# Masking half of the causal scores after the exponential, on GpSimd, with the products with v one slot later

## The chip, the core and the metric

One core of a Trainium2 chip runs the whole program. Its engines are TensorE (PE in the profile, its weight loads PEld), VectorE (DVE), ScalarE (ACT), GpSimd (POOL) and SyncE (SP, which here only starts transfers). The metric is the time of one execution in microseconds on the device. Several executions are timed and their median is given; one more is profiled.

## What is computed

Four residual layers over 16 batches of 256 tokens with 128 features: attention, a routed feed-forward with 8 experts, causal attention, a feed-forward with 2 experts and a shared part. The change lies in the causal attention, 16 heads of 8 features:

```
x = x + _layernorm(_L0_attn_ref(_layernorm(x, axis=-1), ...), axis=-1)
x = x + _layernorm(_L0_ffn_ref(_layernorm(x, axis=-1), ...), axis=-1)
x = x + _layernorm(_L1_attn_ref(_layernorm(x, axis=-1), L1_attn_W, L1_attn_b), axis=-1)
x = x + _layernorm(_L1_ffn_ref(_layernorm(x, axis=-1), ...), axis=-1)

def _L1_attn_ref(x, W, b):
    qkv = jnp.einsum('btc,oc->bto', x, W) + b
    ...
    att = jnp.einsum('bhtd,bhsd->bhts', q, k) / math.sqrt(D)
    att = jnp.where(jnp.tril(jnp.ones((T, T), dtype=bool)), att, -jnp.inf)
    att = jax.nn.softmax(att, axis=-1)
    y = jnp.einsum('bhts,bhsd->bhtd', att, v)
    return y.transpose(0, 2, 1, 3).reshape(B, T, C)
```

## The kernel before

Both attentions are written by one class, `Attention`, and one loop, `run_attention`; the second has `causal` set. A batch passes through the loop in stages, so one iteration works on five batches at once: the first layer norm of one (`prepare`), projection to q and k and their split into three bfloat16 parts of another (`project`), scores for finding row maxima (`find_max`, then `fold_max`), transposed scores, exponentials and products with v (`attend`), and the last half of the output and the second layer norm (`finish`). Iterations are numbered by the batch that they attend to, from -4 to 16; 2 to 9 run in a hardware loop.

An iteration has twelve slots in the causal attention. Each engine runs its own hand-written order through them, and semaphores join the engines; nothing is reordered. In a slot TensorE does one unit of transposed scores (`scores_T`), then whatever else is due there, then one unit of scores for the maxima (`scores`), then a pair of products with v (`p_v`). The units of transposed scores of a batch are, for each quarter of four heads: two units of two heads for the first tile of 128 keys (kt 0, all 256 queries), and one unit of four heads for the second tile (kt 1, only queries 128 to 255). Both kinds have a 128x128 diagonal part to mask. Slots 2, 5, 8 and 11 hold the kt 1 units.

The mask is a product: before the scores, TensorE writes `mask_k` (-1e30 above the diagonal) through an identity into the bank (line 1574), and the scores are added to it (line 1577). ScalarE turns a bank into probabilities (`exp`, line 976), in float32, in a ring of four tiles `probs` that lies in the tile `stage`. `p_v` (line 1592) multiplies them with v, kt 0 and kt 1 of a quarter one behind the other; `pv_slot` says in which slot: two slots after the exponential of kt 1. The two products of quarters 0 and 1 are copied from their bank by ScalarE (`o_out`, line 983), transposed by TensorE (`o_transpose`, line 1602) and normalised by VectorE (`o_norm`, lines 1180 and 1184), and so are those of quarters 2 and 3, in the next iteration (`finish`).

The maxima take another way: VectorE reduces the score banks (`row_max`, line 1164), GpSimd splits the maxima into parts (`split_max`, lines 790 to 796), TensorE transposes them in slot 9 (`max_transpose`, line 1518), ScalarE copies them to `mT` (`max_out`, line 937), and SyncE starts a transfer of mT into the rows of `q_stack` that shift the scores. The first transposed scores of the next batch wait for it (`sig.shifted`).

GpSimd's order in an iteration is `split_low` of q and k (lines 777 to 781, released by ScalarE's `split_hi`, line 959), `split_max`, `pre_norm` (765 to 770) and `post_norm` (803 to 812). In iterations -3, -1, 1, 3, 5, 7 and 9 a block of results of the routed layer is normalised too: `route_post` (748) before split_max, `route_add` (757) before pre_norm, and on VectorE the three steps of `RESULT_SLOTS`. Ahead of iterations 15 and 16 GpSimd, VectorE and TensorE get work of the last feed-forward stage (`neighbours`): `ff_norm` (882 to 886) ahead of iteration 15, `ff_copies` (891, 893) ahead of iteration 16 on GpSimd, `ff_route` on VectorE between them. The feed-forward stage begins on TensorE with three transposes (line 1750) and its first products (line 1758).

## Time and profile before

| | us |
|---|---|
| median of 3 runs | 951.9 |
| lowest and highest | 950.71 to 953.99 |
| profiled execution | 953.97 |
| its span, from first to last instruction | 952.2 |

| engine | busy, share of the span |
|---|---|
| TensorE | 815.1 us, 86% |
| VectorE | 541.5 us, 57% |
| ScalarE | 472.5 us, 50% |
| GpSimd | 450.8 us, 47% |

The stages lie one behind the other: the first attention to about 325 us, the routed layer to about 470, the second attention to about 763, and the last feed-forward stage to the end. Times within the trace are counted from the span's start. A line of the trace is a group of instructions in a row from one line of the kernel; a matmul's end is modelled, so that a row of TensorE may reach a little into the next.

### The profile page before, as it was taken

To read this page: it belongs to the slowest core of one execution; us is meant where nothing else is said; L and a number is where in the kernel's file an instruction comes from. 1 tells how busy PE (TensorE), PEld (TensorE's weight loads), DVE (VectorE), ACT (ScalarE), POOL (GpSimd) and SP (SyncE) were. 2 spreads that over 40 slices of the span, in tenths; PEclk is the share of its full clock that TensorE was granted. 3 is DMA by queue.
4 is the path that set the end of the run, shared out by engine and by line. 5 is a ranking of instruction groups with operands and counts; after the bars stand their busy time and mean duration, and the time that the engine had idled before them with its cause. 6 is when DMAs were issued, how large, how long until landed. Compare 5 with 4: busy or idle time off the path is not lost.

```text
span 952.2 us, 21718 instructions
## 1 busy us (share of the span) xinstructions
PE 815.1 (86%) x7074; PEld 581.3 (61%) x7074; DVE 541.5 (57%) x1599; ACT 472.5 (50%) x958; POOL 450.8 (47%) x646
## 2 busy tenths in 40 slices
PE   3799999999988428888348999999999899999995
PEld 2366666666646317777225676667676577777774
DVE  2667787878787372333326767786866522333221
ACT  2167777777756203333112565656565644444442
POOL 4335454545423306777443556565643444444440
PEclk8589999999999757999756999999999999999998
DMA  3454454544312025777643333323332000000000
GB/s 98 136 138 123 131 140 121 147 120 127 96 38 68 13 100 191 277 293 272 195 110 118 89 115 89 116 87 114 88 116 70 3 1 13 11 11 12 11 11 23
DMA packets 70857, 95.96 MB, mean 101 GB/s; under 512 B 8067, under 2 KB 58531, under 8 KB 66179
## 3 DMA queue, kind: packets, MB, share of 16 engines
q1 hardware_dynamic: 68291, 89.95, 30.7%
q0 software_dynamic: 2496, 5.12, 2.1%
q8 instruction: 39, 0.64, 0.3%
q14 instruction: 31, 0.25, 0.1%
HBM read 51.74 MB, written 19.33 MB: 75 GB/s over the span
## 4 chain that ended last, share of the span: by engine, by line
PE 53%; DMA 13%; DVE 11%; POOL 9%; issue 8%; SPq 3%; ACT 3%; DVEq 0%; POOLq 0%; ACTq 0%
PE banks L1767 8%; PE banks L1758 8%; PE banks L1592 8%; PE banks L1557 7%; PE banks L1577 6%; DMA q_stack<-qk_dram 5%; DMA q_stack<-mT 4%; DVE nmax L1164 3%; PE banks L1534 3%; POOL routed_y L850 3%; PE banks L1574 3%; POOL work L843 2%; DMA work<-routed_x,token 2%; PE banks L1554 2%; SPq L642 1%
## 5 line engine op out<-in xcount | busy, mean ns | idle before, releaser
L1164 DVE TENSOR_REDUCE nmax<-banks 128x2 f32<-128x512 f32 (+1 forms) x448 | 298.9, 685 | 131.8 <-PE banks L1557 127.5
L976 ACT ACTIVATE stage<-banks 128x512 f32<-128x512 f32 x448 | 260.4, 600 | 127.7 <-PE banks L1577 124.1
L1557 PE MATMUL banks<-k_stack,q_stack 72*128 72x256 bf16 (+1 forms) x1024 | 182.8, 273 | 15.9 <-DMA q_stack<-qk_dram 8.5
L1577 PE MATMUL banks<-q_stack,k_stack 75*128 75x256 bf16 (+1 forms) x1024 | 173.8, 263 | 4.4 <-DMA q_stack<-mT 2.3
L1557 PEld LDWEIGHTS banks<-k_stack,q_stack 72*128 72x128 bf16 x1024 | 92.3, 102 | 57.1 <-DVE nmax L1164 25.8
L1592 PE MATMUL banks<-stage,v 128*32 128x256 f32 (+1 forms) x2048 | 125.5, 363 | 1.4 <-ACT stage L976 1.4
L1767 PEld LDWEIGHTS banks<-late 128*128 128x128 f32 x768 | 98.9, 192 | 38.2 <-issue 38.2
L1577 PEld LDWEIGHTS banks<-q_stack,k_stack 75*128 75x128 bf16 x1024 | 89.7, 99 | 50.4 <-issue 24.5
L1071 ACT ACTIVATE late<-banks,late 128x512 f32<-128x512 f32 x96 | 66.0, 687 | 82.8 <-PE banks L1758 82.8
L777 POOL TENSOR_TENSOR work<-work 128x512 f32<-128x512 f32 x32 | 37.1, 1158 | 143.0 <-ACT work L959 143.0
L1767 PE MATMUL banks<-late 128*128 128x128 f32 x768 | 99.8, 275 | 0.0
L1758 PE MATMUL banks<-late 128*128 128x512 f32 x192 | 95.6, 593 | 0.0
L1592 PEld LDWEIGHTS banks<-stage,v 128*32 128x32 f32 x2048 | 53.9, 110 | 48.3 <-issue 15.8
L1554 PE MATMUL banks<-mask_q,ident_bf 128*128 128x256 bf16 (+1 forms) x192 | 62.5, 325 | 8.7 <-DVE nmax L1164 6.0
L1574 PE MATMUL banks<-mask_k,ident_bf 128*128 128x256 bf16 (+1 forms) x192 | 60.5, 315 | 3.6 <-DMA q_stack<-mT 2.8
L983 ACT ACTIVATE work<-banks 128x512 f32<-128x512 f32 x64 | 38.2, 597 | 48.2 <-PE banks L1592 48.1
L1433 DVE TENSOR_TENSOR late<-banks,late 128x512 f32<-128x512 f32 x8 | 5.5, 692 | 88.2 <-PE banks L1767 88.2
L1380 DVE TENSOR_SCALAR work<-banks,late 128x128 f32<-128x128 f32 x78 | 23.8, 348 | 55.8 <-PE banks L1692 53.1
L897 POOL TENSOR_TENSOR late<-late,neg_half 128x4 f32<-128x4 f32 x8 | 8.1, 1017 | 85.9 <-DVE late L1443 85.9
L803 POOL TENSOR_TENSOR post_rstd<-post_ve,neg_half 128x2 f32<-128x2 f32 x32 | 22.6, 707 | 55.1 <-DVE post_nmean L1212 55.1
L843 POOL DMA_INDIRECT work<-routed_x,token x39 | 37.9, 971 | 20.4 <-issue 11.3
L850 POOL DMA_INDIRECT routed_y<-stage,owner x39 | 38.5, 987 | 17.3 <-issue 9.5
(199 smaller groups left out, 1263.7 us busy)
## 6 DMA issues: line engine op xcount, KB each, us to landing
late<-late SPq DMA_DIRECT2D x39, 578.0 KB
k_stack<-qk_dram SPq DMA_DIRECT2D x96, 192.0 KB
q_stack<-qk_dram SPq DMA_DIRECT2D x96, 192.0 KB
qk_dram<-work SPq DMA_DIRECT2D x64, 192.0 KB, 2.3
late<-L_ffn_W SPq DMA_DIRECT2D x16, 256.0 KB, 6.4
late<-routed_y SPq DMA_DIRECT2D x8, 256.0 KB, 4.3
out<-x SPq DMA_DIRECT2D x7, 256.0 KB, 2.3
x<-L_attn_x SPq DMA_DIRECT2D x3, 512.0 KB, 7.7
```

What stands on the lines that cost most here:

```text
L843: pool.indirect_dma_start(s_x[:, ring, :], None, routed_x, bass.IndirectOffsetOnAxis(token[:, s:s + 1], 0))\
L850: pool.indirect_dma_start(routed_y, bass.IndirectOffsetOnAxis(owner[:, s:s + 1], 0), s_y[:, ring, :], None)\
L976: act.activation(probs[:, m % RING, j:j + heads, q0:SEQ], ps_st[:, a.bank(b, u, T_BANKS), 0:heads * (SEQ - q0)].rearrange("p (h q) -> p h ...
L1071: act.activation(f_h[:, u % 4, :], hidden_bank(u), ACT.Relu, bias=mb1[:, u // FC, u % FC:u % FC + 1])\
L1164: dve.tensor_reduce(nmax[:, b.pair, qt, h:h + heads], ps_s[:, a.bank(b, u, S_BANKS), :].rearrange("p (h k) -> p h k", h=heads), AX.X, ALU.max,
L1554: pe.matmul(bank[:, :, keys - P:keys], ident_bf[:], mask_q[:].unsqueeze(1).to_broadcast([P, heads, P]), start=True, stop=False, skip_group ...
L1557: last = pe.matmul(bank[:, h, :], q_stack[0:STACK, b.ring, h0 + h, qt * P:(qt + 1) * P], k_stack[0:STACK, b.ring, h0 + h, 0:keys], start=n ...
L1574: pe.matmul(bank[:, :, 0:P], ident_bf[:], mask_k[:].unsqueeze(1).to_broadcast([P, heads, P]), start=True, stop=False, skip_group_check=True)
L1577: last = pe.matmul(bank[:, h, :], k_stack[0:SHIFT + PARTS, b.ring, h0 + h, kt * P:(kt + 1) * P], q_stack[0:SHIFT + PARTS, b.ring, h0 + h, ...
L1592: last = pe.matmul(ps_o[VW * j:VW * (j + 1), quarter % 2, q0:SEQ], v[:, b.ring, kt, quarter * HPQ + j, :], probs[:, m % RING, j, q0:SEQ], ...
L1758: pe.matmul(hidden_bank(u), mw1[:, m, c * P:(c + 1) * P], f_xT[:, pair, m, :], start=True, stop=True)\
L1767: last = pe.matmul(y_bank(pair)[:, t, :], f_h[:, u % 4, t * P:(t + 1) * P], mw2[:, m, c, :], start=u == 0 and t == 0, stop=u == UNITS - 1, ...
```

## The change

The kt 1 units of the second attention lose their mask product. Their probabilities are computed unmasked, and GpSimd then sets the part above the diagonal to zero in place with one select over 128 partitions, four heads and 128 queries (`mask_late`), four times a batch. A new semaphore, `masked_late`, tells TensorE, whose kt 1 product with v waits for it and for the probabilities. All products with v of the second attention come one slot later, and with them the late copy and transpose (`o_late` 4 instead of 3). On VectorE the last step of a routed result goes from slot 6 to slot 8; on GpSimd `route_add` goes behind `pre_norm`. The wait for probabilities in `p_v`, in both attentions, now names the unit of its own tile.

```diff
-        self.pv_slot = [lasts[m + 1 - m % 2] + 2 for m in range(PVS)]
+        self.lasts = lasts
+        self.pv_slot = [lasts[m + 1 - m % 2] + (3 if causal else 2) for m in range(PVS)]
 
         if causal:
-            at = {"xn": 0, "qk": 2, "o_late": 3, "v": 6, "max": 9, "o_early": 10}
+            at = {"xn": 0, "qk": 2, "o_late": 4, "v": 6, "max": 9, "o_early": 10}
...
+                def mask_late(b, quarter):
+
+                    m = quarter * TPB + 1
+                    wait_alone(pool, sig.probs, a.through(b, a.lasts[m]), consts)
+                    p = probs[:, m % RING, :, P:SEQ]
+                    pool.affine_select(out=p, in_=p, compare_op=ALU.is_ge, fill=0.0, base=0, pattern=[[0, HPQ], [1, P]],
+                                       channel_multiplier=-1).then_inc(sig.masked_late, 1)
+
...
+                    if a.causal and finish:
+                        mask_late(finish, 3)
+                    if a.causal and attend:
+                        mask_late(attend, 0)
                     if project:
                         split_low(project)
...
                     if result is not None:
                         route_post(result[0])
+                    if a.causal and attend:
+                        mask_late(attend, 1)
                     if fold_max:
                         split_max(fold_max)
...
+                    if a.causal and attend:
+                        mask_late(attend, 2)
+                    if prepare:
+                        pre_norm(prepare)
                     if result is not None:
                         route_add(result[0])
-                    if prepare:
-                        pre_norm(prepare)
...
-                        if slot == 2 and finish:
+                        if slot == a.at["o_late"] - 1 and finish:
                             o_out(finish, 1)
...
-            RESULT_SLOTS = {2: route_post_stats, 3: route_post_moments, 6: route_post_norm}
+            RESULT_SLOTS = {2: route_post_stats, 3: route_post_moments, 8: route_post_norm}
...
-                    if a.causal:
+                    masked_here = a.causal and kt == 0
+                    if masked_here:
                         pe.matmul(bank[:, :, 0:P], ident_bf[:], mask_k[:].unsqueeze(1).to_broadcast([P, heads, P]),
                                   start=True, stop=False, skip_group_check=True)
...
-                    pe.wait_ge(sig.probs, a.through(b, a.pv_slot[m] - 2))
+                    pe.wait_ge(sig.probs, a.through(b, a.lasts[m]))
+                    if a.causal and kt:
+                        pe.wait_ge(sig.masked_late, b.x * QUARTERS + quarter + 1)
```

TensorE in the loop, slots 7 and 8, before: scores for the maxima of slot 7 (1554 mask, 1557), the products with v (1592), then slot 8 with its mask product (1574), transposed scores (1577) and scores for the maxima.

```order
L1554 MATMUL banks<-mask_q,ident_bf 128x512
L1557 MATMUL banks<-k_stack,q_stack 128x128 x4
L1586 REGISTER_ALU
L1592 MATMUL banks<-stage,v 32x256 x4
L1592 MATMUL banks<-stage,v 32x128 x4
L1574 MATMUL banks<-mask_k,ident_bf 128x512
L1577 MATMUL banks<-q_stack,k_stack 128x128 x4
L211 REGISTER_ALU
L1554 MATMUL banks<-mask_q,ident_bf 128x512
L1557 MATMUL banks<-k_stack,q_stack 128x128 x4
```

The same place now (1572 and 1575 are the scores for the maxima, 1596 the transposed scores, 1613 the products with v):

```order
L1572 MATMUL banks<-mask_q,ident_bf 128x512
L1575 MATMUL banks<-k_stack,q_stack 128x128 x4
L212 REGISTER_ALU
L1596 MATMUL banks<-q_stack,k_stack 128x128 x4
L212 REGISTER_ALU
L1572 MATMUL banks<-mask_q,ident_bf 128x512
L1575 MATMUL banks<-k_stack,q_stack 128x128 x4
L1613 MATMUL banks<-stage,v 32x256 x4
L1607 REGISTER_ALU
L1613 MATMUL banks<-stage,v 32x128 x4
```

The products with v have gone behind the scores of slot 8, whose 128x512 mask product is gone.

GpSimd in an iteration of the loop with results, before, from the end of split_low (781) through the power of the results (748) and split_max (790 to 796) to the addition (757):

```order
L781 TENSOR_TENSOR work<-work 128x2x256
L751 ISA
L748 ISA
L748 TENSOR_TENSOR r_rstd<-r_ve,neg_half 128x4
L216 ISA
L790 CAST nmax_parts<-nmax 128x2x16
L792 TENSOR_TENSOR nmax_rest<-nmax,nmax_parts 128x32
L794 CAST nmax_parts<-nmax_rest 128x2x16
L796 TENSOR_TENSOR nmax_parts<-nmax_rest,nmax_parts 128x2x16
L756 REGISTER_ALU
L757 ISA
L757 TENSOR_TENSOR x<-x,late 128x512
```

The same place now (750 is the power, 791 the select, 800 to 806 split_max):

```order
L753 ISA
L750 ISA
L750 TENSOR_TENSOR r_rstd<-r_ve,neg_half 128x4
L217 REGISTER_ALU
L791 AFFINE_SELECT stage<-stage 128x4x128
L217 ISA
L800 CAST nmax_parts<-nmax 128x2x16
L802 TENSOR_TENSOR nmax_rest<-nmax,nmax_parts 128x32
L804 CAST nmax_parts<-nmax_rest 128x2x16
L806 TENSOR_TENSOR nmax_parts<-nmax_rest,nmax_parts 128x2x16
L217 REGISTER_ALU
L791 AFFINE_SELECT stage<-stage 128x4x128
```

A select stands on either side of split_max, and the addition has left this place for the one behind pre_norm.

GpSimd at the end of the second attention, before: `ff_norm` (882 to 886), post_norm of batch 14, `ff_copies` (891, 893), post_norm of batch 15.

```order
L882 TENSOR_TENSOR late<-late,neg_half 128x4
L883 TENSOR_TENSOR xn<-x,late 128x512
L886 TENSOR_TENSOR xn<-xn,late 128x512
L803 TENSOR_TENSOR post_rstd<-post_ve,neg_half 128x2
L804 TENSOR_TENSOR o<-o,post_nmean 128x256
L808 TENSOR_TENSOR o<-o,post_rstd 128x256
L812 TENSOR_TENSOR x<-x,o 128x256
L891 TENSOR_TENSOR late<-xn,late 128x512
L893 TENSOR_TENSOR late<-xn,late 128x512
L803 TENSOR_TENSOR post_rstd<-post_ve,neg_half 128x2
```

The same place now (900 to 904 ff_norm, 813 to 822 post_norm, 909 and 911 ff_copies):

```order
L900 TENSOR_TENSOR late<-late,neg_half 128x4
L901 TENSOR_TENSOR xn<-x,late 128x512
L904 TENSOR_TENSOR xn<-xn,late 128x512
L791 AFFINE_SELECT stage<-stage 128x4x128 x4
L813 TENSOR_TENSOR post_rstd<-post_ve,neg_half 128x2
L814 TENSOR_TENSOR o<-o,post_nmean 128x256
L818 TENSOR_TENSOR o<-o,post_rstd 128x256
L822 TENSOR_TENSOR x<-x,o 128x256
L909 TENSOR_TENSOR late<-xn,late 128x512
L911 TENSOR_TENSOR late<-xn,late 128x512
L791 AFFINE_SELECT stage<-stage 128x4x128
```

Four selects, the last of batch 14 and three of batch 15, follow ff_norm, and the last of batch 15 follows ff_copies.

## Rows read from the trace of the kernel before

**Rows 1.** Windows: us, busy of each engine (instructions), PEclk, DMA share, GB/s

```profile
643.64:675.34 31.70, 30.65 (x346) 22.06 (x344) 23.87 (x72) 19.81 (x39) 18.86 (x31) 1.00 0.33 102
675.34:690.81 15.47, 15.37 (x174) 10.99 (x172) 10.88 (x30) 10.16 (x20) 9.11 (x17) 1.00 0.34 100
```

**Rows 2.** Timeline of TensorE in iteration 10: start us, us, what

```profile
675.34 0.27 PE L1574 MATMUL banks<-mask_k,ident_bf 128*128 128x256 bf16 x1
...
679.47 0.27 PE L1574 MATMUL banks<-mask_k,ident_bf 128*128 128x256 bf16 x1
...
684.88 0.86 PE L1592 MATMUL banks<-stage,v 128*32 128x256 f32 x16
685.66 0.39 PE L1574 MATMUL banks<-mask_k,ident_bf 128*128 128x512 bf16 x1
685.89 0.39 PE L1577 MATMUL banks<-q_stack,k_stack 75*128 75x128 bf16 x4
...
686.56 0.27 PE L1574 MATMUL banks<-mask_k,ident_bf 128*128 128x256 bf16 x1
```

**Rows 3.** Timeline of ScalarE, end of split_hi in iteration 9, slots 8 and 9 of 10

```profile
664.53 0.62 ACT L959 ACTIVATE work<-work 128x512 bf16<-128x512 f32 x1
...
685.80 0.60 ACT L983 ACTIVATE work<-banks 128x512 f32<-128x512 f32 x1 [0.66 <-PE banks L1592]
686.32 0.60 ACT L976 ACTIVATE stage<-banks 128x512 f32<-128x512 f32 x1
...
687.59 0.36 ACT L937 ACTIVATE mT<-banks 64x256 bf16<-64x256 f32 x1
```

**Rows 4.** Groups by form, GpSimd: busy us, mean ns of one, idle before

```profile
L779 POOL CAST work<-work 128x512 bf16<-128x512 f32 x32 | 19.5, 610 | 4.2
...
L858 POOL TENSOR_SCALAR_AFFINE_SELECT work<-work 128x256 bf16<-128x256 bf16 x2 | 1.2, 626 | 0.0
...
L728 POOL TENSOR_SCALAR_AFFINE_SELECT ident<-ident 128x128 f32<-128x128 f32 x1 | 0.3, 292 | 0.2 <-POOL rank_i L726 0.2
```

**Rows 5.** Timeline of GpSimd in iteration 9, which has results

```profile
665.24 1.16 POOL L777 TENSOR_TENSOR work<-work 128x512 f32<-128x512 f32 x1 [4.64 <-ACT work L959]
...
668.33 1.02 POOL L748 TENSOR_TENSOR r_rstd<-r_ve,neg_half 128x4 f32 x1
669.32 0.21 POOL L790 CAST nmax_parts<-nmax 128x32 bf16<-128x32 f32 x1
...
671.19 1.27 POOL L757 TENSOR_TENSOR x<-x,late  x1 [0.60 <-DVE late L1136]
672.63 0.71 POOL L765 TENSOR_TENSOR rstd<-ve,neg_half 128x2 f32<-128x2 f32 x1 [0.17 <-DVE nmean L1156]
...
674.63 0.71 POOL L803 TENSOR_TENSOR post_rstd<-post_ve,neg_half 128x2 f32<-128x2 f32 x1
...
676.95 0.73 POOL L812 TENSOR_TENSOR x<-x,o 128x256 f32 x1 [0.26 <-POOL o L808]
```

**Rows 6.** Timeline of TensorE ahead of iteration 0

```profile
509.71 0.61 PE L1554 MATMUL banks<-mask_q,ident_bf 128*128 128x512 bf16 x1 [1.21 <-DMA q_stack<-qk_dram]
```

**Rows 7.** Timeline of TensorE and GpSimd, from iteration 15 to the feed-forward stage

```profile
749.97 0.28 PE L1574 MATMUL banks<-mask_k,ident_bf 128*128 128x256 bf16 x1 [1.19 <-DMA q_stack<-mT]
...
753.44 1.04 POOL L886 TENSOR_TENSOR xn<-xn,late 128x512 f32<-128x512 f32 x1
...
757.22 0.60 PE L1602 MATMUL banks<-ident,work 128*128 128x128 f32 x4
...
762.29 1.27 POOL L893 TENSOR_TENSOR late<-xn,late 128x512 f32<-128x512 f32 x1
...
764.54 2.74 PE L1758 MATMUL banks<-late 128*128 128x512 f32 x6
```

**Rows 8.** Windows of TensorE alone: us, busy (instructions), PEclk, DMA share, GB/s

```profile
460.00:464.00 4.00, 0.48 (x5) 0.84 0.13 42
...
520.00:522.00 2.00, 2.00 (x14) 0.82 0.46 139
```

More of the change, by code:

```diff
@@ L86, in __init__ @@
         self.pv_done = sem("a_pv_done")
+        self.masked_late = sem("a_masked_late")
         self.o_sb = sem("a_o_sb")
@@ L1577, in scores_T @@
                         last = pe.matmul(bank[:, h, :], k_stack[0:SHIFT + PARTS, b.ring, h0 + h, kt * P:(kt + 1) * P],
-                                         q_stack[0:SHIFT + PARTS, b.ring, h0 + h, q0:SEQ], start=not a.causal, stop=True,
-                                         skip_group_check=a.causal)
+                                         q_stack[0:SHIFT + PARTS, b.ring, h0 + h, q0:SEQ], start=not masked_here, stop=True,
+                                         skip_group_check=masked_here)
                     last.then_inc(sig.st_ps, 1)
```

## The prediction

> **What bounds the kernel now.** I read the page's slices first: in the second attention, between about 470 and 763 us, TensorE is busy nearly all the time at full clock. Then the windows of single iterations: iterations 8 and 9 take 31.70 us together with 30.65 of TensorE busy, iteration 10 takes 15.47 with 15.37 [rows 1]. "Iteration" means one turn of twelve slots, its start the first transposed scores of its batch; iteration 9 and every other odd one up to it, and no later one, also normalises a block of routed results, iteration 10 does not.
>
> TensorE's order inside iteration 10 [rows 2] says what is really late. Slot 9 starts 686.56 - 675.34 = 11.22 us in. From there a chain of other engines runs beside it: ScalarE finishes a 128x512 exponential, copies the transposed maxima (mT, 687.59), a DMA puts them into q_stack, and the next iteration begins at 690.81, 3.22 us after that copy started [rows 1, 3]. TensorE is busy for 15.37 of the 15.47, with ends that are modelled and reach a little far, so it waits 0.1 to 0.3 there. It and this chain end almost together: shortening one alone moves the bound to the other.
>
> **The change, part by part.**
>
> *Mask products.* Four products of 128x512 leave each iteration; one holds TensorE 685.89 - 685.66 = 0.23 us [rows 2], so 0.9 us: at most 14.5 of work where there was 15.4. If nothing else were late, 16 iterations would give 14 us.
>
> *Products with v, one slot later.* In the new order, slots 0 to 8 hold the same work less three masks, so slot 9 starts at 11.22 - 0.68 = 10.54, and the pair of products with v (0.78 us, 684.88 to 685.66) is the last thing before it: it starts at 9.76. ScalarE copies its result 0.92 us after its start (684.88 to 685.80), holds 0.52 us for it (685.80 to 686.32), and that copy stands ahead of the exponential of slot 9 and of mT [rows 2, 3]. So mT starts at 9.76 + 0.92 + 0.52 + 0.52 = 11.72 and the next iteration at 11.72 + 3.22 = 14.94. The chain, and not TensorE (14.5), sets an iteration without results: 15.47 - 14.94 = 0.53 us won, and some 0.5 us becomes a wait for that DMA.
>
> *The select on GpSimd.* No row has its form, 128x4x128 in f32. Below, a plain cast of as many elements: 0.61 us. The select of 128x128 takes 0.29; a line from it to the cast begins at 0.18 for no elements. Above, the 128x256 select over 32 short rows: 0.63, twice that is 1.25; less those 0.18, counted twice there, it is 1.08 [rows 4]. I take 0.64, the cast and a little for four rows, because its rows are long, like those of the 128x128 select, and not 8 elements short, like those of the 128x256 one; both ends go into the range. The Trainium skill, "GPSIMD Engine Reference", section "Performance pitfalls for Q7 kernels", gives a compare-and-select loop 1.03 or 2.03 cycles an element by how it is unrolled: for 512 elements, as estimates at its 1.2 GHz, 0.44 or 0.87 us before a start-up. The second would put the select near 1.05 and the sum near rival A.
>
> *What is queued behind it.* GpSimd works in order, and three of the four selects stand in a loop with everything else it does [rows 5]: split_low 3.09 us (665.24 to 668.33), the result's power 0.99, split_max 1.27 (669.32 to 671.19 less 0.60 idle), the result's addition 1.27, pre_norm 2.00, post_norm 3.05 (674.63 to 676.95 + 0.73). In the new order split_low starts when ScalarE has copied the products of slot 2, done an exponential and split_hi: slot 3 begins at 4.13 before (679.47), 3.90 now, so the products start at 3.12 and split_low at 3.12 + 0.92 + 0.52 + 0.52 + 0.62 + 0.09 = 5.79 [rows 2, 3, 5]. The second select ends at 5.79 + 3.09 + 0.64 = 9.52; the half of the products that wants it (a third of the columns) starts at 9.76 + 0.52 = 10.28. Without results nothing waits. With them the power stands ahead, 10.51, and TensorE waits 0.3. In that iteration GpSimd goes on: split_max, select, pre_norm, addition, post_norm, then the last select, which the products of the next slot 2 want. The whole round, split_low to split_low, is 3.09 + 0.99 + 0.64 + 1.27 + 0.64 + 2.00 + 1.27 + 3.05 + 0.64 = 13.59, then 0.05 to TensorE (an estimate), 0.40 from there to the copy, and 0.52 + 0.52 + 0.62 + 0.09: 15.79. So a pair costs 15.8 + 14.9 = 30.7 against 31.70: 1.0 us won, 4.5 us over iterations 1 to 9. Iterations 0 and 10 to 14, without results, win 0.5 each: 3.1.
>
> *Result work moved.* The normalisation goes two slots later on VectorE and the addition behind pre_norm on GpSimd. The addition stood 0.60 us waiting for that normalisation before, with pre_norm behind it [rows 5]; in the new place both lie beside other work. I count nothing more for that: the pair's 30.7 is set by the rounds above. Before iteration 0, pre_norm no longer waits for the addition; TensorE there waits 1.21 us for q_stack [rows 6], whose data can come earlier, while maxima and split_max stay. I take 0.8, bounds 0 and 1.2.
>
> *First attention.* The waits on probabilities are split, nothing else: zero, its products being long ready.
>
> *The end.* Here the selects meet work that was put on GpSimd for the feed-forward stage. In iteration 15 its first normalisation stands ahead of the four selects. It ends at 753.44 + 1.04 = 754.48, 4.51 us after the iteration's start at 749.97, and its start hangs on VectorE, not on TensorE being faster [rows 7]. The select then ends at 5.2; the half-product would run at 1.5. From there to the transposes of slot 10 (7.25 before, 757.22) lie 5.75, less three masks: these come at 5.2 + 5.05, 3.0 later. Next, the two feed-forward copies stand ahead of the very last select. Those copies decide the end of the attention already (762.29 + 1.27 = 763.56, first feed-forward product at 764.54, 0.98 later). Those 0.98 hold a step to TensorE, for which I take 0.05, and two of the three blocks of input transposes, 0.46 each. Now come the select, 0.69 with that step, half-product 0.40 and copy 0.60 [rows 3], the transposes of that result and only then all three input blocks, 4 x 0.46: 3.5, so 2.5 later. Together 5.5 us lost.
>
> *The clock there.* TensorE will have waited some 5 us nearly idle just before the feed-forward stage. In a like stretch, five products in 460 to 464, the granted clock fell from 2.4 towards 1.2 GHz (mean 0.84), and once work was dense again from 515.23 it came back only in 520 to 522 (0.82) [rows 8]. Four to five microseconds at half speed cost 2.0 to 2.5; I take 2.0, bounds 0 and 4. By the Trainium skill, "TensorE: Matmul & The Clock Gate", section "Part 1: The HAM clock gate", the slow clock is the default and only activity releases it; that speaks against a change that trades products for waiting, and the steady iterations, 0.6 us idle of 15, give it no hold while the end does.
>
> **Sum.** Won: 3.1 + 4.5 + 0.8 = 8.4. Lost: 5.5 + 2.0 = 7.5. Net 0.9 us less. The profiled execution took 953.97 (span 952.2), 2.1 above the median of the runs; against the median I get 951.9 - 0.9 = 951.0.
>
> **Rivals.**
> A. *The select is dear (1.08 to 1.25 us).* For: the 128x256 row. Against: the 128x128 row. With three in each result round and two at the end, a tenth of a microsecond a select costs 1.5 us: the sum is nought at 0.70, and slower by 2.9 from about 0.89. At 1.08 the round is 15.79 + 1.32 = 17.1, a pair 32.05, losing 1.6 where 4.5 were won; the end loses 0.9 more. Net +6.1: 958.0, slower. At 1.25 the round without results, 13.5 + 1.8, is 15.4 and bounds every iteration: 965.
> B. *The rounds are shorter and the clock holds.* GpSimd's operations can start 0.03 us ahead of their predecessor's end (668.33 + 1.02 against 669.32 [rows 5]); with seven such steps the pair falls by 0.2, 0.9 us more over the loop, and without the 2.0 for the clock the net is -3.8: 948.1. Against: the five idle microseconds.
> C. *The end is worse.* The clock falls in iteration 15 as well, where TensorE waits 3.7 us, and stays low longer: 2 to 3 us more, 953.5.
> D. *It does nothing in the loop*, since the q_stack chain, lengthened by the copy ahead of it, ends as late as before; then only the end counts: 951.9 + 7.5 - 0.8 = 958.6. Against: the same additions give 15.47 for iteration 10 as it is.
>
> **How the numbers follow.** My case 0.45, A 0.20, B 0.22, C 0.08, D 0.05. The likeliest is 951.0; its own spread, some 2.5 either way, comes from the 0.8, the 2.0 and a few tenths per pair. The range reaches past B, to 946 (the 1.2 before iteration 0 and B's own tenths), and to A's nearer end and D, 959; A's far end stays outside. A difference under 0.3% (2.9 us) can't be told from none here: faster needs 949.0 or less, slower 954.8 or more. Faster: B, and a fifth of my case, 0.30. Slower: A, D and a part of C and of mine, 0.30. Same: 0.40.
>
> **What would show it.** The select's row: about 0.64 us, 64 of them, and 1.0 or more for A. Iteration 10 near 14.9 with TensorE waiting about 0.5 for q_stack at its start. An iteration with results near 15.4, waiting a little at the products of slot 8. In iteration 15 a wait of 3 to 4 us at the products with v, and between the last feed-forward copy and the first feed-forward product 3 to 4 us instead of 0.98, with a granted clock under 1.00 behind it. If that wait is missing, the order on GpSimd was not what released it, and the change is faster than I say; if the loop's iterations stay near 15.8, the select or the copy ahead of the exponential is the step that failed.

## Result: 0.99% slower, and where the time went

The changed kernel takes 959.77 us in the median of 4 runs (957.76 to 962.92), the kernel before 951.31 beside it (948.81 to 953.99). The ratio is 1.0099, with a 95% interval from 1.0057 to 1.0142. The forecast was 951.0 with a range to 959; the change is slower by 8.5 us.

The profiled execution took 957.76 (span 956.0), only 3.8 over that of before. The two differ ahead of the change already: in the first 40 us the granted clock had a mean of 0.69 before and 1.00 after, and the second attention's first transposes come at 475.33 before and 470.72 after. I therefore compare from these transposes to the first feed-forward product. That stretch takes 289.21 us before and 297.61 after, 8.40 more, as much as the medians differ; what follows it takes 187.66 and 187.67.

| stretch, us | before | after | difference | forecast |
|---|---|---|---|---|
| first transposes to iteration 0 | 39.90 | 38.57 | -1.3 | -0.8 |
| iterations 0 to 9 | 160.11 | 159.61 | -0.5 | -5.0 |
| iterations 10 to 14 | 74.63 | 74.47 | -0.2 | -2.6 |
| iteration 15 to the first feed-forward product | 14.57 | 24.96 | +10.4 | +7.5 |
| sum | 289.21 | 297.61 | +8.4 | -0.9 |

The windows of iteration 9 (with results), 10 (without) and 15, of the profile after (us, busy time of PE, PEld, DVE, ACT and POOL with instructions, granted clock, DMA share, GB/s; compare [rows 1]):

```profile
652.41:668.90 16.49, 14.90 (x169) 10.54 (x169) 14.25 (x43) 9.83 (x19) 11.96 (x19) 1.00 0.35 103
668.90:683.97 15.07, 14.40 (x173) 10.61 (x169) 11.09 (x30) 9.86 (x19) 11.69 (x21) 1.00 0.34 104
743.37:768.33 24.96, 15.54 (x144) 10.43 (x145) 7.87 (x32) 9.38 (x17) 11.85 (x15) 0.73 0.01 1
```

TensorE's work has shrunk as forecast, from 15.4 to 14.4 us in iteration 10, which takes 15.07 for 15.47. Iteration 9 took 16.04 before and takes 16.49 now. TensorE's waits in these two, from its timeline:

```profile
652.41 0.28 PE L1593 MATMUL banks<-mask_k,ident_bf 128*128 128x256 bf16 x1 [0.66 <-DMA q_stack<-mT]
664.13 0.30 PE L1536 MATMUL banks<-ident_bf,nmax_parts 128*64 128x128 bf16 x2 [0.18 <-POOL nmax_parts L806]
667.68 0.28 PE L1572 MATMUL banks<-mask_q,ident_bf 128*128 128x256 bf16 x1 [1.26 <-DVE nmax L1182]
683.97 0.28 PE L1593 MATMUL banks<-mask_k,ident_bf 128*128 128x256 bf16 x1 [0.67 <-DMA q_stack<-mT]
```

Iteration 10 ends with the wait for q_stack that was forecast. Iteration 9 has lost it: TensorE's last scores of slot 11 wait 1.26 us for a row maximum of VectorE. No wait for a select stands in either. VectorE's timeline tells why the maximum is late. The first block has its three slow lines after, the second the same lines before, the third the GpSimd lines that run beside them after:

```profile
658.32 1.00 DVE L1130 TENSOR_TENSOR r_ve<-r_mv,gate_eps 128x4 f32 x1
...
662.25 0.64 DVE L1229 TENSOR_SCALAR post_ve<-post_mv 128x2 f32<-128x2 f32 x1
...
665.27 1.75 DVE L1154 TENSOR_SCALAR late<-late,r_nmean,r_rstd  x4
```

```profile
666.13 0.28 DVE L1112 TENSOR_TENSOR r_ve<-r_mv,gate_eps 128x4 f32 x1
...
669.35 0.20 DVE L1211 TENSOR_SCALAR post_ve<-post_mv 128x2 f32<-128x2 f32 x1
...
669.87 1.10 DVE L1136 TENSOR_SCALAR late<-late,r_nmean,r_rstd  x4
```

```profile
658.14 1.16 POOL L779 TENSOR_TENSOR work<-work 128x512 f32<-128x512 f32 x1 [2.31 <-ACT work L977]
...
662.22 0.64 POOL L791 TENSOR_SCALAR_AFFINE_SELECT stage<-stage 128x512 f32<-128x512 f32 x1
...
664.84 0.80 POOL L767 TENSOR_TENSOR rstd<-ve,neg_half 128x2 f32<-128x2 f32 x1 [0.17 <-DVE nmean L1174]
665.51 0.61 POOL L768 TENSOR_TENSOR xn<-x,nmean 128x256 f32<-128x256 f32 x1
```

r_ve starts 0.18 us into split_low's first operation and ends as that one does (659.32 and 659.30); before, it started 0.89 into it ([rows 5], 665.24) and ended with it too. post_ve ends with the select (662.89 and 662.86). The normalisation's four pieces now run beside pre_norm; before, they ran beside the short operations of split_max, and then GpSimd stood waiting for them. Together 0.72 + 0.44 + 0.65 = 1.81 us, all ahead of the last row maxima. By the Trainium skill, "SBUF — State Buffer", section "Who interferes with whom", VectorE and GpSimd share one pair of ports, held for a whole instruction, and VectorE's operations with two inputs from SBUF or in a two-port mode need it; the trace agrees, with r_ve at 1.00 for 0.28, but not for every pair of operations, as e6 shows below.

The select's group on the page (busy us, mean ns of one, idle before) is the price that the forecast had to estimate:

```profile
L791 POOL TENSOR_SCALAR_AFFINE_SELECT stage<-stage 128x512 f32<-128x512 f32 x64 | 40.4, 637 | 32.9 <-ACT stage L994 32.7
```

It takes 0.637 us; 0.64 was taken. The end, answering to [rows 7]: TensorE first, then GpSimd.

```profile
748.18 0.66 PE L1613 MATMUL banks<-stage,v 128*32 128x128 f32 x8 [3.19 <-POOL stage L791]
...
763.69 0.66 PE L1613 MATMUL banks<-stage,v 128*32 128x128 f32 x8 [5.53 <-POOL stage L791]
765.06 1.11 PE L1623 MATMUL banks<-ident,work 128*128 128x128 f32 x4 [0.71 <-ACT work L1001]
...
768.33 1.02 PE L1779 MATMUL banks<-late 128*128 128x512 f32 x2
```

```profile
746.41 1.04 POOL L904 TENSOR_TENSOR xn<-xn,late 128x512 f32<-128x512 f32 x1
747.40 1.22 POOL L791 TENSOR_SCALAR_AFFINE_SELECT stage<-stage 128x512 f32<-128x512 f32 x2
...
761.69 1.26 POOL L911 TENSOR_TENSOR late<-xn,late 128x512 f32<-128x512 f32 x1
762.91 0.64 POOL L791 TENSOR_SCALAR_AFFINE_SELECT stage<-stage 128x512 f32<-128x512 f32 x1
```

Both waits are the forecast ones: one select stands behind ff_norm (904), the last one behind ff_copies (911). The clock in the same stretches (TensorE alone: us, busy, granted clock, DMA share, GB/s):

```profile
743.37:748.18 4.81, 1.62 (x18) 0.92 0.00 0
748.18:763.69 15.51, 9.98 (x102) 0.72 0.01 2
763.69:768.50 4.81, 4.10 (x25) 0.57 0.00 0
```

With each wait the granted clock falls from 1.00, to means of 0.72 and 0.57, towards the lower of its two levels (0.50, 1.2 GHz).

### The profile page after: what moved, and what is told of

It reads as the page before. It is cut to its first block, busy times and chain, and to the rows that moved or that the text cites. A ratio compares the mean times of both kernels' runs of the same rounds, so it can differ in the third digit from the quotient of the medians.

```text
span 956.0 us, 21822 instructions
## 1 busy us (share of the span) xinstructions
PE 804.2 (84%) x7010; PEld 574.7 (60%) x7010; DVE 547.5 (57%) x1599; ACT 471.9 (49%) x958; POOL 490.2 (51%) x710
## 4 chain that ended last, share of the span: by engine, by line
PE 49%; DMA 13%; DVE 12%; issue 9%; POOL 9%; SPq 3%; ACT 3%; DVEq 0%; POOLq 0%; ACTq 0%
PE banks L1788 8%; PE banks L1779 8%; PE banks L1613 7%; PE banks L1575 7%; DMA q_stack<-qk_dram 6%; PE banks L1596 6%; DMA q_stack<-mT 4%; DVE nmax L1182 4%; PE banks L1552 3%; POOL routed_y L868 3%; POOL work L861 2%; DMA work<-routed_x,token 2%; PE banks L1572 2%; SPq L644 2%; PE banks L1593 1%
## 5 line engine op out<-in xcount | busy, mean ns | idle before, releaser
L791 POOL TENSOR_SCALAR_AFFINE_SELECT stage<-stage 128x512 f32<-128x512 f32 x64 | 40.4, 637 | 32.9 <-ACT stage L994 32.7
```

The source lines that it names most:

```text
L791: pool.affine_select(out=p, in_=p, compare_op=ALU.is_ge, fill=0.0, base=0, pattern=[[0, HPQ], [1, P]], channel_multiplier=-1).then_inc(sig ...
```

## The experiments

Each was timed beside the kernel before. "With results" is iteration 9, "without" iteration 10, "end" the time from the start of iteration 15 to the first feed-forward product, all from one profiled execution.

| run | median, us | ratio to before (95%) | with | without | end |
|---|---|---|---|---|---|
| before | 951.31 | 1 | 16.04 | 15.47 | 14.57 |
| changed | 959.77 | 1.0099 (1.0057 to 1.0142) | 16.49 | 15.07 | 24.96 |
| e1_end_order | 948.81 | 0.9984 (0.9955 to 1.0014) | 16.48 | 15.10 | 17.80 |
| e2_result_back | 956.34 | 1.0038 (1.0004 to 1.0072) | 16.26 | 15.06 | 24.88 |
| e3_no_select | 947.01 | 0.9943 (0.9912 to 0.9973) | 15.97 | 14.94 | 16.42 |
| e4_moves_alone | 946.39 | 0.9966 (0.9937 to 0.9994) | 15.58 | 15.52 | 14.58 |
| e5_end_clear | 948.12 | 1.0001 (0.9974 to 1.0028) | 16.49 | 15.09 | 16.02 |
| e6_moments_early | 943.22 | 0.9955 (0.9935 to 0.9975) | 15.27 | 15.62 | 16.01 |
| e7_mT_first | 944.86 | 0.9954 (0.9926 to 0.9983) | 16.49 | 14.62 | 16.03 |
| e8_products_as_before | 961.67 | 1.0154 (1.0117 to 1.0192) | 16.41 | 17.21 | 16.55 |
| e9_combined | 943.41 | 0.9919 (0.9885 to 0.9953) | 15.35 | 15.22 | 16.01 |
| e10_before_tuned | 945.91 | 0.9947 (0.9918 to 0.9975) | 15.21 | 15.22 | 15.40 |

**The order at the end (e1).**

```diff
                     if a.causal and finish:
                         mask_late(finish, 3)
+                    if a.causal and i == BATCHES:
+                        ff_copies(0)
...
                     if a.causal and attend:
                         mask_late(attend, 1)
+                    if a.causal and i == BATCHES - 1:
+                        ff_norm(0)
...
-                if i == BATCHES - 1:
-                    ff_norm(0)
-                if i == BATCHES:
-                    ff_copies(0)
```

> The changed kernel with one thing moved: at the end of the second attention GpSimd does the feed-forward normalisation behind the second select of batch 15 instead of ahead of the last select of batch 14, and the two feed-forward copies behind the last select of batch 15 instead of ahead of it. My theory (the selects queued behind this work, and the clock that falls while TensorE waits, cost 10.4 us): the time from the start of iteration 15 to the first feed-forward product falls from 24.96 to 14 to 16 us with the granted clock at 1.00, the whole to 949 to 951. The rival, that the selects themselves are what the end waits for, wherever they stand: it stays above 20 us, the whole above 955.

The end falls from 24.96 to 17.80 and the whole to 948.81: most of the end's loss was the order on one queue, and the rival (above 20 us) falls. The end is 1.8 us longer than the most that I expected, at a granted clock of 0.84 and not 1.00, since one thing still stood ahead of the last select, post_norm of batch 14 (windows as above, all engines):

```profile
741.86:759.66 17.80, 13.47 (x145) 9.38 (x145) 8.19 (x33) 9.06 (x17) 12.04 (x16) 0.84 0.01 2
```

```profile
754.61 0.65 PE L1613 MATMUL banks<-stage,v 128*32 128x128 f32 x8 [3.04 <-POOL stage L791]
```

**The result work put back (e2).**

```diff
-            RESULT_SLOTS = {2: route_post_stats, 3: route_post_moments, 8: route_post_norm}
+            RESULT_SLOTS = {2: route_post_stats, 3: route_post_moments, 6: route_post_norm}
...
+                    if result is not None:
+                        route_add(result[0])
                     if prepare:
                         pre_norm(prepare)
-                    if result is not None:
-                        route_add(result[0])
```

> The changed kernel with the work on routed results put back: its normalisation on VectorE in slot 6 again, its addition on GpSimd ahead of pre_norm again. My theory (in the new place the normalisation meets GpSimd's work, takes 1.75 instead of 1.10 us, and the row maxima behind it make TensorE wait 1.3 us in slot 11): an iteration with results falls from 16.49 to 16.0 or less and the wait in slot 11 goes, the whole to 957 or less. The rival, that GpSimd's round with three selects, or VectorE's work as a whole, sets an iteration with results whatever the order: it stays at 16.3 to 16.6, the whole at 959 to 961.

Neither side is right, though the whole, 956.34, is inside what my theory allowed. The normalisation is back at 1.11 us and the wait in slot 11 is gone, but iteration 9 takes 16.26, between the two: another row maximum is late now, that of slot 9, by 0.81.

```profile
655.85 1.00 DVE L1130 TENSOR_TENSOR r_ve<-r_mv,gate_eps 128x4 f32 x1
659.78 0.64 DVE L1229 TENSOR_SCALAR post_ve<-post_mv 128x2 f32<-128x2 f32 x1
660.73 1.11 DVE L1154 TENSOR_SCALAR late<-late,r_nmean,r_rstd  x4
```

```profile
662.88 0.39 PE L1572 MATMUL banks<-mask_q,ident_bf 128*128 128x512 bf16 x1 [0.81 <-DVE nmax L1182]
```

So the move costs 0.23 us an iteration here and is not the main part; r_ve and post_ve are slow in both.

**The moves alone, on the kernel before (e4).**

```diff
-            RESULT_SLOTS = {2: route_post_stats, 3: route_post_moments, 6: route_post_norm}
+            RESULT_SLOTS = {2: route_post_stats, 3: route_post_moments, 8: route_post_norm}
...
                     if prepare:
                         pre_norm(prepare)
+                    if result is not None:
+                        route_add(result[0])
```

(The old call of route_add is gone.)

> The kernel before with only the work on routed results moved, as the change does it: normalisation in slot 8, addition behind pre_norm; masks as before. My theory (the move itself makes VectorE collide with GpSimd and the row maxima late): an iteration with results grows from 16.05 to 16.3 or more with a wait of TensorE for row maxima in slot 11, the whole to 952 to 954. The rival, that the move is harmless and only the selects make it dear: 16.0 to 16.1, the whole 950.5 to 952.

My theory falls. The normalisation does meet GpSimd's work, but an iteration with results becomes shorter, 15.58 for 16.04, and TensorE is busy in 15.46 of it:

```profile
668.52 1.74 DVE L1136 TENSOR_SCALAR late<-late,r_nmean,r_rstd  x4
```

```profile
655.96:671.54 15.58, 15.46 (x172) 10.99 (x172) 12.86 (x42) 9.88 (x20) 8.89 (x14) 1.00 0.34 103
```

r_ve and post_ve take 0.28 and 0.20 us here, as before. My reading, which no run tests by itself: with the mask products in place TensorE leaves VectorE time enough, and fewer maxima stand behind the normalisation in slot 8 than in slot 6. The same move gains 0.46 us in one kernel and costs 0.23 in the other. I formed the theory anew: not the place of one operation, but the sum of VectorE's delays ahead of the last row maximum, which a faster TensorE no longer covers.

**No selects (e3).** All four calls of mask_late and the wait for masked_late are taken out.

> The changed kernel without the selects and without the waits for them; the part above the diagonal of the second key tile stays unmasked. My theory: nothing of the end's 10.4 us is left (iteration 15 to the first feed-forward product at 13 to 14.5 us), the iterations without results stay at 14.9 to 15.1, since the copy ahead of the exponential and the transfer into q_stack bound them and not GpSimd, and an iteration with results falls to 15.7 to 16.2. The whole is 944 to 947. The rival, that the selects bound the loop: the iterations without results fall to 14.6 or less, and the whole under 942.

The iterations without results stay at 14.94, with 2.4 us less of work on GpSimd: the select does not bound them. With results 15.97: the select's part in the loss there is 16.49 - 15.97 = 0.52, and post_ve, back at 0.20, is 0.44 shorter. What remains is VectorE's: r_ve still takes 0.99, the normalisation 1.74, and TensorE waits 0.99 for a row maximum in slot 11. I missed the end: without selects it still takes 16.42, 1.9 more than before, at a granted clock of 0.84:

```profile
743.06:759.48 16.42, 13.53 (x145) 9.57 (x145) 9.47 (x41) 9.39 (x17) 9.52 (x12) 0.84 0.01 1
```

So the clock can fall at this seam without a select: here behind the wait of 1.52 us for mT ahead of iteration 15 (granted 0.56 from 744.11 to 747.80), and again behind the waits for the feed-forward copies (0.50 from 757.72 to 759.48).

**Nothing ahead of the last select (e5).** On top of e1, post_norm of batch 14 goes behind ff_copies.

> As e1_end_order, and at the end of the attention GpSimd does the post-norm of batch 14 behind the two feed-forward copies, so that nothing but selects stands ahead of the last select. My theory (what is left of the end's loss is the 3.0 us that TensorE waits for the last select behind this post-norm, and the half clock behind that wait): the time from the start of iteration 15 to the first feed-forward product falls from 17.8 to 14.5 to 15.5 us with the granted clock at 1.00 up to that product, the whole to 944.5 to 946.5. The rival, that the two copies or the last transposes bound the end at this length anyway: 16.5 us or more, the whole at 948 to 950.

The last wait for a select shrinks from 3.04 to 0.18 us, and the end to 16.02, half a microsecond more than I allowed for; the whole is 948.12, 1.6 us more, where the rival had it:

```profile
752.83 0.86 PE L1617 MATMUL banks<-stage,v 128*32 128x128 f32 x16 [0.48 <-POOL stage L791]
753.87 0.42 PE L1617 MATMUL banks<-stage,v 128*32 128x128 f32 x8 [0.18 <-POOL stage L791]
755.00 0.66 PE L1627 MATMUL banks<-ident,work 128*128 128x128 f32 x4 [0.71 <-ACT work L1005]
756.99 0.69 PE L1775 MATMUL banks<-ident,late 128*128 128x128 f32 x4 [1.33 <-POOL late L917]
```

The two copies decide the end again, as before the change. It is still 1.45 us longer than before, for two reasons. VectorE's first pair for ff_route takes 2.13 us where it took 1.28, beside the last selects; and from the end of the copies to the first product it takes 1.82 us where it took 0.98, at a granted clock of 0.50 and not the 1.00 that I expected. The 1.8 us that the profile shows against e1 are not to be seen in the medians (948.81 and 948.12, beside different runs of before).

**The moments one slot earlier (e6).** This takes r_ve out of split_low's way, on top of e5.

```diff
-            RESULT_SLOTS = {2: route_post_stats, 3: route_post_moments, 8: route_post_norm}
+            RESULT_SLOTS = {1: route_post_stats, 2: route_post_moments, 8: route_post_norm}
```

> As e5_end_clear, and VectorE takes the statistics and moments of a routed result in slots 1 and 2 instead of 2 and 3. My theory (r_ve takes 1.00 instead of 0.28 us since it meets the first operation of split_low, and everything of VectorE behind it comes later, the row maxima of slot 11 last): r_ve takes 0.3 us or less, an iteration with results falls from 16.49 to 15.7 to 15.9, the wait in slot 11 to 0.6 or less, and the whole is 3 us under e5_end_clear. The rival, that VectorE is filled in such an iteration whatever meets GpSimd where: 16.3 to 16.5, the whole as e5_end_clear.

```profile
651.13 0.17 DVE L1134 TENSOR_TENSOR r_ve<-r_mv,gate_eps 128x4 f32 x1
...
656.10 0.17 DVE L1233 TENSOR_SCALAR post_ve<-post_mv 128x2 f32<-128x2 f32 x1
...
658.58 1.32 DVE L1158 TENSOR_SCALAR late<-late,r_nmean,r_rstd  x4
```

```profile
646.78:662.05 15.27, 14.68 (x169) 10.52 (x169) 12.84 (x43) 9.86 (x19) 11.16 (x18) 1.00 0.32 99
662.05:677.67 15.62, 14.61 (x168) 10.54 (x169) 11.04 (x30) 9.87 (x19) 12.45 (x22) 1.00 0.35 107
```

All three lines are shorter again, VectorE is busy 12.84 us for 14.25, and the wait in slot 11 is gone: 15.27 for 16.49. That is more than I expected. A part goes back in the iteration behind it (15.62 for 15.09), where a product with v now waits 0.28 for a select; the pair wins 31.58 - 30.89 = 0.69 us. The whole is 4.9 us under e5, more than the 3.1 of four and a half pairs. VectorE's delay is shown as the cause of the lost iterations with results, and the place of the moments as its first link: post_ve, too, starts 0.5 us earlier and no longer meets the select. The edit does two things at once, though: r_ve is no longer lengthened, and 1.2 us of statistics go into a slot in which VectorE had time to spare. Their shares are not separated; that VectorE is busy 1.4 us less speaks for the lengthening. Not every operation side by side is lengthened either: post_ve now runs beside GpSimd's power of the results and takes 0.17.

```profile
655.61 1.02 POOL L750 TENSOR_TENSOR r_rstd<-r_ve,neg_half 128x4 f32 x1
```

**mT ahead of the exponential (e7).** In slot 9 ScalarE runs max_out between o_out and exp, on top of e5.

> As e5_end_clear, and in slot 9 ScalarE copies mT ahead of the exponential instead of behind it. My theory (an iteration without results ends with the chain through mT and the transfer into q_stack, which TensorE waits 0.65 us for): the copy comes 0.3 us earlier, and such an iteration falls from 15.07 to 14.7 to 14.8; the iterations with results stay at 16.4 to 16.5. The whole is 2 to 3 us under e5_end_clear. The rival, that TensorE's own work with ends reaching further than modelled sets 15.0: no change in either.

Iteration 10 falls from 15.09 to 14.62, TensorE's wait for q_stack from 0.69 to 0.22, and the iterations with results stay at 16.49. The chain through mT is what ends an iteration without results, as the prediction had it:

```profile
665.75:680.37 14.62, 14.40 (x173) 10.61 (x169) 10.84 (x30) 9.97 (x19) 11.38 (x20) 1.00 0.31 91
```

**Products with v as before (e8).** pv_slot is two slots behind the exponential again and o_late 3, on top of e5.

> As e5_end_clear, but with the products with v and the late copy and transpose where they stood before the change, one slot earlier. My theory (a select is ready 9.5 us into an iteration, and these products would want the second at 8.9): TensorE waits 0.5 to 1.0 us for it in an iteration without results and 1.0 to 2.0 in one with results; these take 15.5 to 16.1 and 17.0 to 17.7, the whole 12 to 18 us above e5_end_clear. The rival, that the earlier copy of the result, and with it mT, makes up for it: 15.2 or less and 16.6 or less, the whole within 2 us of e5_end_clear.

The whole is 1.54% slower than before, 13.6 us above e5. The direction and the total are as I expected, the place is not: iteration 9 is not longer (16.41), and it is the one behind it, without results, that takes 17.21. There the select of the last quarter of the batch before stands behind the addition of the results and post_norm, and TensorE waits 1.92 for it:

```profile
683.00 0.43 PE L1617 MATMUL banks<-stage,v 128*32 128x128 f32 x8 [1.92 <-POOL stage L791]
```

**All three (e9), and the kernel before with what needs no select (e10).** e9 has the edits of e5, e6 and e7; e10 is the kernel before with those of e4, e6 and e7.

> The changed kernel with the end cleared (as e5_end_clear), the moments of a routed result one slot earlier (as e6_moments_early) and mT ahead of the exponential (as e7_mT_first). My theory (each takes away another wait that stood last): iterations with results 15.0 to 15.3 us, without them 14.65 to 14.9, the end 16.0, the whole 939.5 to 941.5. The rival, that the same 0.5 us is won only once, since either the chain through q_stack or the row maxima end a pair: iterations as in e6_moments_early (15.4 and 15.3), the whole at 943.

> The kernel before, masks as products on TensorE, with what can be had without the select: the work on routed results moved as in the change, its moments one slot earlier, and mT ahead of the exponential. My theory (with the products in place TensorE's 15.4 us of work set an iteration): with or without results it takes 15.4 to 15.6, the end 14.6, the whole 945 to 947, 5 us above e9_combined. The rival, that the waits and not the mask products held the kernel before back: 15.0 to 15.2, the whole at 940 to 942.

```profile
645.76:661.11 15.35, 14.68 (x169) 10.52 (x169) 13.10 (x44) 9.94 (x19) 11.52 (x19) 1.00 0.36 106
661.11:676.33 15.22, 14.61 (x169) 10.55 (x169) 10.89 (x30) 9.98 (x19) 12.14 (x21) 1.00 0.36 109
732.30:748.31 16.01, 13.05 (x144) 8.90 (x145) 6.76 (x23) 9.06 (x17) 10.33 (x13) 0.90 0.01 2
```

```profile
652.62:667.83 15.21, 15.21 (x173) 11.02 (x173) 13.12 (x42) 9.80 (x20) 9.06 (x14) 1.00 0.34 105
667.83:683.05 15.22, 15.22 (x174) 11.00 (x173) 11.14 (x31) 9.91 (x20) 9.83 (x17) 1.00 0.36 104
```

e9 is 0.81% faster than before, but at the rival's numbers: 943.41 in the median, 15.35 and 15.22 us, 0.3 a pair under e6 (30.57 and 30.89) where I had counted on 0.5 and more. In e10, with the masks as products, TensorE has no gap left, and its iterations fall to 15.2, a little under what I took for its work and at the rival's upper edge, while the whole, 945.91, is where the theory had it; it is 0.53% faster than before. The intervals of the two overlap, so whether the select pays once all else is tuned stays open; the profiles favour e9 (279.35 us from the first transposes to the first feed-forward product, 284.29 in e10). Both beat the kernel before and the changed one.

## Why the prediction was wrong

*Mask products: right.* TensorE's work in iteration 10 is 14.40 us; at most 14.5 was forecast.

*Products with v, one slot later: right.* 14.94 was forecast for an iteration without results, 15.07 and 14.89 came (iterations 10 and 11), with the wait of 0.67 for the transfer into q_stack; e7 shows that this chain is the bound.

*The select: right.* 0.64 forecast, 0.637 measured. Rival A falls; e3 shows that its duration does not bound the iterations without results. The two estimates by the Trainium skill, "GPSIMD Engine Reference", section "Performance pitfalls for Q7 kernels", 0.44 and 0.87 us before a start-up, lie on either side of it; the trace is at neither.

*The iterations with results, in "What is queued behind it" and "Result work moved": this step failed.* They said that in the new place both the normalisation and the addition "lie beside other work", counted nothing for that, and let GpSimd's round of 15.79 set an iteration with results; the sum has no term for VectorE. (The sign "near 15.4" does not follow from that 15.79.) GpSimd was at 5.73 with split_low, as worked out (5.79), but the products of slot 8 waited for no select, and the round did not set the end. VectorE did. Its row maxima came 1.26 us late, behind three operations that took 1.81 us longer together beside GpSimd's work. The move itself is the smaller part, 0.23 us an iteration (e2). The rest comes with the select, which post_ve now meets, and with r_ve, which comes 5.91 us into the iteration instead of 6.83 and so meets nearly the whole of split_low's first operation. I had looked at what each engine's queue holds and not at whether two operations side by side on VectorE and GpSimd keep their durations, though [rows 5] show GpSimd standing idle for that very normalisation. Iterations with results take 16.49 instead of 15.8; with 15.1 instead of 14.94 for the others, iterations 0 to 9 win 0.5 us where 5.0 were forecast. e6 gets 1.2 us of each such iteration back, and 0.7 of each pair. A pair takes 31.56 us, 15.8 an iteration, so by the forecast's last sign the step that failed would be the select or the copy ahead of the exponential. The copy was as forecast, and the select has a share only by what it does to VectorE (0.52 us of an iteration with results, e3).

*Iterations 10 to 14:* 2.3 of the miss of 2.4 lie in iteration 13, which took 16.49 us; TensorE waited 1.52 for a transfer into q_stack there.

```profile
722.93 0.39 PE L1572 MATMUL banks<-mask_q,ident_bf 128*128 128x512 bf16 x1 [1.52 <-DMA q_stack<-qk_dram]
```

Behind this wait the granted clock fell here too: it was 0.58 from 722.93 to 727.00, and from the wait's end to iteration 14 lie 7.75 us, where e1 took 6.32 at 1.00. In e1, whose program is the same up to there, and in e2, which differs only where results are normalised, iteration 13 took 14.17 and 14.25, with waits of 0.63 and 0.69; in e3 the wait was 1.36. Why the transfer's lateness varies stays open, and whether it is part of the 8.5 us in the medians.

*The end: the mechanism right, the size short.* 5.5 for the order and 2.0 for the clock were forecast, 10.4 came. By parts: up to the transposes of slot 10, 12.69 for 7.25, +5.4 (3.0 forecast); from there to the end of the copies +0.6 (nothing forecast; 0.5 of it is VectorE's first pair for ff_route, 1.79 us for 1.28, beside GpSimd's post_norm); from there to the first feed-forward product 5.38 for 0.98, +4.4 (2.5 forecast, without the clock). Of the 2.9 that were not forecast more than half is the clock: it fell in iteration 15 too, as rival C had it with a chance of 0.08. The slots from 748.77 to 756.06 took 7.29 us, the same ones in e5 at full clock 5.14 (745.76 to 750.90), so 2.2 there; the four blocks of transposes at the end took 3.27 (765.06 to 768.33) where 4 x 0.46 = 1.84 were counted, so 1.4. Together 3.6 for the clock where 2.0 were taken, 4 the bound. By the Trainium skill, "TensorE: Matmul & The Clock Gate", section "Part 1: The HAM clock gate", the slow clock is the default and activity releases it; the trace agrees, with 0.72 and 0.57 here and 1.00 in iterations 9 and 10.

*Before iteration 0:* 1.3 us won where 0.8 were taken, just outside its bounds, and the runs do not bear out the step named. That stretch takes 39.84 us in e4, which has the moves alone, against 39.90 before, and 39.14 in e2, where pre_norm waits for the addition again. What shortened it stays open.

The range missed because A was the only rival of weight on its slow side. D's 958.6 comes close, but by luck: its chain through q_stack did get shorter (15.07 for 15.47 in iteration 10), and the loop lost most of its gain to VectorE instead. A row-maxima rival would have followed from the same numbers: in iteration 9 before, TensorE already waits 0.76 us for a row maximum.

```profile
672.01 0.39 PE L1554 MATMUL banks<-mask_q,ident_bf 128*128 128x512 bf16 x1 [0.76 <-DVE nmax L1164]
```

## What to carry to other kernels

When work is moved onto an engine's queue, look at the end of the pipeline first: at the seam to the next stage other work already stands in that queue, and here the order of a few instructions, with the clock that fell behind it, cost 9 us, more than the 7.6 that the whole loop was forecast to win. When the bound engine gets faster, list every engine that feeds it back, and ask of each how much of its delay the old bound used to hide. And a move is good or bad only with what bounds beside it: the same two edits won 0.46 us an iteration in one kernel and lost 0.23 in the other.

## What I had not expected of the hardware

A VectorE operation of 4 numbers a partition took 1.00 us instead of 0.17 (e6) when it started beside a GpSimd operation of 1.16 us; it ended with it. Row reductions did not lengthen beside the same work (0.69 us), nor did post_ve beside the power (0.17, e6). And the wait of 3.19 us was followed by some 6 us at about half clock, which cost another 2.2.
